# Attention stage of a fused transformer block: three orders changed on ScalarE and TensorE

## The chip, the cores and the metric

The kernel runs on one core of a Trainium2 chip. The metric is the time on the device of one execution, in microseconds (us). The engines are named as in the profile: PE is TensorE (matmuls; PEld are its weight loads), ACT is ScalarE, DVE is VectorE, POOL is GpSimd, SP is SyncE, which issues the DMAs.

## The reference

Eight images are cut into 36 patches each and embedded into 192 features; 512 text tokens follow, so that a batch has 548 tokens. Then one attention with three heads of 64 features and a mixture of 16 experts, each on a layer norm and each added to its input:

```
h = concat(patches @ W.T + b, txt)                     # 8 x 548 x 192
x = layernorm(h)
q, k, v = x @ Wq.T, x @ Wk.T, x @ Wv.T                 # 3 heads
s = (q @ k.T) / 8 * decay                              # gamma ** (m - l) for m >= l, else 0
o = softmax(s) @ v
o = (o - mean(o)) / sqrt(var(o) + eps)                 # per batch and head, over tokens and features
h = h + (o * gn_weight + gn_bias) @ Wo.T
h = h + experts(layernorm(h))                          # top 8 of 16 experts, gelu
```

Scores below the diagonal are zero, not masked out, so the softmax counts them too.

## The kernel before

The attention stage is a loop over the eight batches, written out. One turn of it is called a body here, body 0 to body 7, and each engine has its own `body(b, ...)` with its instructions in a fixed order; semaphores are the only link between them. An engine that waits holds up everything behind it in its own list. The bodies overlap: body b finishes head 2 of batch b-1 (called t), runs batch b, adds the projection of batch b-2, and prepares x of batch b+1. Behind the bodies comes the expert stage, some two thirds of the time.

TensorE multiplies float32 values as pairs of a rounded part ("hi") and a remainder ("lo"). So a PSUM result is copied twice: ACT rounds it (`copy`, L694) and DVE subtracts (`sub`, L1090). PSUM has eight banks, all of which are shared by turns; most waits in the bodies keep an engine from a bank that another must still read.

What a body does, by engine:

- PE: `qk` (L1501) makes q and k of heads 0 and 1 and then both of head 2 from x, in three tiles (PSUM banks 4 and 5, 1 and 2, 6 and 7) of five passes each. Three passes take the first 128 features of x (`xa_hi`, `xa_lo`), two take the last 64 (`xb`, hi and lo above one another). Then `probs_transpose(t, 2)` (L1589) transposes head 2's probabilities of the batch before, in four groups; `scores_pair` (L1537) makes the scores of heads 0 and 1, `attend(t, 2)` (L1617) multiplies the transposed probabilities with v, `scores_third` makes the scores of head 2, `values` v, and `project(b - 2)` (L1574) the output projection, from body 2 on. Then come transposes and attend of head 0, transposes of head 1, `x_transpose(b + 1)` (L1484, both 128-column chunks, five transposes each), attend of head 1, and `gn_sums`.
- ACT: `qk_round` (L745) copies q, k and head 2's q and k; `o_copy` (L795) copies an attend's output and sums it, `square` (L808) sums its squares, `exps` (L761) are the exponentials of a head, tile by tile, `v_copy` (L752), `pt_copy` (L779) the transposed probabilities, group by group, `x_hi` (L737) the chunks of x.
- DVE: `qk_rest` (L1111) the remainders of q and k, the statistics of batch b+2 (L1044), `apply_decay` (L1119, line L1127) scales the scores of a head, finds each row's maximum and signals the exponentials, `normalise` (L1136) makes the denominators (L1141 on) and scales the probabilities (L1149). The order is: decay of heads 0 and 1, `normalise` of head 0, decay of head 2, `normalise` of head 1, `add_attention` (L1158, line L1165, three additions), `x_ext` (L1095, line L1099: row sums that are appended to x in PSUM), `x_lo`, `normalise` of head 2.
- POOL: the layer norm of the next x (`norm_next`, L566, lines L573 and L575), the split of a share of w1 (L589, L592) and the group norm of o, whose sums it gets from `gn_totals` on ACT.

Bank use around the change: chunk 0 of x goes to banks 1 and 2, chunk 1 to 6 and 7. The projection uses banks 2, 3 and 7, which the three additions read in that order. v comes through banks 7, 3 and 4, so the projection waits for v's second copy. Head 1's transposed probabilities use 6, 0, 3 and 5.

Of the kernel before, what the change touches and what calls it, by code (L numbers as in the profile page):

```python
# [32 lines left out]
P = 128  # L33
# [117 lines left out]
def nth(b, per, k):  # L151

    return b * per + k


def early_fusion(nc, first_patches, patches, txt, tok_w, tok_b, gammas, gn_w, gn_b, attn_w, w1, w2, out):
# [9 lines left out]
    with ctx:  # L166
# [523 lines left out]
        def _(sc_eng):  # L690
# [167 lines left out]

            def body(b, tail, later, more, ahead):
                t = b - 1  # L860
                qk_round(b, 0)
                qk_round(b, 1)
                if tail:
                    o_copy(t, 1, O_BANKS[1])
                qk_round(b, 2)
                if tail:
                    pt_copy(t, 2, (0, 1))
                qk_round(b, 3)
                if tail:
                    pt_copy(t, 2, (2, 3))  # L870
                a.wait_ge(qk_hi, nth(b, 5, 4))
                copy(k2_hi[0:HD, :], k2_hi[HD:P, :]).then_inc(qk_hi, 1)
                if tail:
                    square(t, 0)
                if not more:
                    second_norm(0)
                exps(b, 0, (0, 1))
                if not tail:
                    a.wait_ge(emb_done, 3)
                    embedded(emb[0:HD, 1, IMG:B * IMG], ps[0:HD, IMG_REST, 0:(B - 1) * IMG], 1).then_inc(emb_copied, 1)  # L880
                exps(b, 0, (2, 3, 4))
                v_copy(b, (0,))
                exps(b, 1, (0,))
                v_copy(b, (1,))
                exps(b, 1, (1,))
                v_copy(b, (2,))
                exps(b, 1, (2, 3, 4))
                if tail:
                    o_copy(t, 2, O_BANKS[2])
                    square(t, 1)  # L890
                pt_copy(b, 0)
                if more:
                    exps(b, 2, (0, 1))
                    pt_copy(b, 1)
                    x_hi(b + 1, 0)
                    o_copy(b, 0, O_BANKS[0])
                    x_hi(b + 1, 1)
                    if tail:
                        gn_totals(t)
                    exps(b, 2, (2, 3, 4))  # L900
                else:
                    x2_round(0, 0, LAST_X2[0])
                    exps(b, 2, (0,))
                    pt_copy(b, 1, (0, 1))
                    x2_round(0, 1, LAST_X2[1])
                    pt_copy(b, 1, (2, 3))
                    o_copy(b, 0, LAST_O[0])
                    logits_exp(0)
                    exps(b, 2, (1, 2, 3, 4))
                    comb_copy(0, LAST_X2[1])  # L910
                    o_copy(b, 1, LAST_O[1])
                    gn_totals(t, LAST_GN[t])
# [530 lines left out]
        def _(pe):  # L1443
# [37 lines left out]

                return aw_hi[:, 0, c0:c1], aw_lo[:, 0, c0:c1], aw_hi[:, 1, c0:c1], aw_lo[:, 1, c0:c1]

            def x_transpose(b):  # L1484
                if isinstance(b, int) and b == 0:
                    pe.wait_ge(first_normed, 2)
                else:
                    pe.wait_ge(xn_ready, nth(b - 1, 1, 1))
                    if b >= 2:
                        pe.wait_ge(o_copied, nth(b - 2, 3, 3))  # L1490
                for c in range(2):
                    if c == 0 and b >= 3:
                        pe.wait_ge(wo_added, nth(b - 3, 3, 3))
                    if c == 1 and b:
                        pe.wait_ge(pt_copied, nth(b - 1, 4 * H, 4 + 1))
                    for I in range(NT):
                        bank, at = (X_BANKS[c], I * P) if I < NT - 1 else (X_BANKS[c] + 1, 0)
                        last = pe.transpose(ps[:, bank, at:at + P], xn[:, I, c * P:(c + 1) * P], ident[:, :])
                    last.then_inc(xt_done, 1)

            def qk(b, tail):  # L1501
                for i in range(3):
                    tile, bank = i, QK_BANKS[i]
                    if i == 0 and not tail:
                        pe.wait_ge(aw_lo_ready, 1)
                    if i == 0 and tail:
                        pe.wait_ge(o_copied, nth(b - 1, 3, 1))
                        pe.wait_ge(pt_copied, nth(b - 1, 4 * H, 4 * 2))
                    ah, al, bh, bl = weights(tile * P, (tile + 1) * P)

                    passes = ((ah, xa_hi, xt_hi, 1), (al, xa_hi, None, 0), (ah, xa_lo, xt_lo, 1), (bh, xb, xt_lo, 2), (bl, xb, None, 0))
                    for p, (w, x, written, k) in enumerate(passes):
                        if i == 0 and written:
                            pe.wait_ge(written, nth(b, 2, k))
                        for n in range(2):
                            last = mm(ps[:, bank + n, 0:HALF], w, x[:, n * HALF:(n + 1) * HALF], p == 0, p == len(passes) - 1)
                    last.then_inc(qk_done, 1)

            def values(b):
                ah, al, bh, bl = weights(QK_W, QK_W + V_W)  # L1520
# [169 lines left out]
            def body(b, tail, later, more, ahead):  # L1690
# [37 lines left out]
                if not more:  # L1728
                    pe.wait_ge(pt_copied, nth(b, 4 * H, 2))
                    x2_transpose(0, 0, LAST_X2[0])  # L1730
                attend(b, 0, O_BANKS[0])
                probs_transpose(b, 1, (0, 1))
                if not more:
                    pe.wait_ge(wo_added, nth(b - 2, 3, 3))
# [7 lines left out]
                    pe.wait_ge(o_copied, nth(t, 3, 3))  # L1742
                probs_transpose(b, 1, (3,))
                if more:
                    x_transpose(b + 1)
                    attend(b, 1, O_BANKS[1])
                else:
                    logits(0, LAST_X2[1])
# [123 lines left out]
```

## Time and profile before

| | |
|---|---|
| median of 3 runs | 754.36 us (753.82 to 755.44) |
| the profiled execution | 754.77 us |
| its span, first to last instruction | 753.0 us |
| mean granted clock of PE | 0.999 of full speed |
| PE, DVE, ACT, POOL busy | 716.2, 556.5, 486.7, 159.5 us |

Times in the rows count from the start of the span. A line of a timeline shows the start, how long the instruction or the run of like instructions took, the engine and line, the operation with output and input, and in brackets the idle time of the engine just before it with what ended it. Instructions on one engine overlap a little: the next one can start before the one ahead is done. The chain that ended last is followed back from the last instruction, at each step to what released it.

### The profile page before, as it was taken

The page shows a single profiled execution, that of the slowest core. Times are in us where ns is not written, and L with a number is a line of the kernel's source. Part 1 is how long each engine was busy: PE and PEld are TensorE (multiplying, and loading weights), DVE is VectorE, ACT ScalarE, POOL GpSimd, SP SyncE. Part 2 cuts the span into 40 slices and gives each one's busy share as a digit, 9 for nine tenths or more (in the row PEclk, how much of TensorE's full clock was granted, in tenths as well). Part 3 has the DMA queues.
Part 4 walks back from the last instruction along what each step waited for, and adds up shares of the span by engine and source line. Part 5 has one row for each costly group of instructions (what it writes and reads, how often), then busy time and mean ns, then how long its engine had stood idle before and what let it go on. Part 6 is the DMA issues. An engine that isn't in the chain of part 4 may idle for free.

```text
span 753.0 us, 13065 instructions
## 1 busy us (share of the span) xinstructions
PE 716.2 (95%) x4205; PEld 597.7 (79%) x4205; DVE 556.5 (74%) x1528; ACT 486.7 (65%) x1133; POOL 159.5 (21%) x282
## 2 busy tenths in 40 slices
PE   5988999999999898999999999999999999999997
PEld 4767888888888677887877887887887887888896
DVE  6887878777866677777777777777777777777675
ACT  2678898888898856455655655655655655655653
POOL 3062555564561773000000000000000000000000
PEclk9999999999999999999999999999999999999999
DMA  6700010110212443542463462563663553551432
GB/s 198 213 23 1 24 44 4 43 45 21 88 45 65 135 139 87 116 120 76 101 165 75 104 168 71 117 150 77 120 147 75 130 140 73 120 150 43 100 84 53
DMA packets 124356, 70.57 MB, mean 94 GB/s; under 512 B 85792, under 2 KB 104288, under 8 KB 124288
## 3 DMA queue, kind: packets, MB, share of 16 engines
q1 hardware_dynamic: 124288, 69.74, 37.5%
q8 instruction: 33, 0.54, 0.3%
q14 instruction: 35, 0.29, 0.2%
HBM read 58.65 MB, written 10.63 MB: 92 GB/s over the span
## 4 chain that ended last, share of the span: by engine, by line
PE 68%; ACT 15%; DVE 9%; issue 3%; DMA 2%; SPq 2%; DVEq 1%; POOL 1%; POOLq 1%
PE ps L1445 65%; ACT pr L774 5%; ACT ot L803 3%; ACT pt L694 2%; PE ps L1594 2%; DVE sc L1127 1%; ACT k_hi L694 1%; DVE st L1044 1%; DMA gate<-comb_dram 1%; ACT v L694 1%; DMA pat<-patches 1%; ACT squares L812 1%; DVE ps L1099 1%; DVE xb L1090 1%; DVE k_lo L1090 1%
## 5 line engine op out<-in xcount | busy, mean ns | idle before, releaser
L928 ACT ACTIVATE act<-ps 128x512 f32<-128x512 f32 (+1 forms) x216 | 124.5, 577 | 188.9 <-PE ps L1445 187.3
L1334 DVE TENSOR_TENSOR act<-act,gate 128x512 f32<-128x512 f32 (+1 forms) x216 | 145.3, 673 | 104.5 <-ACT act L928 80.7
L1445 PE MATMUL ps<-x,w_hi 128*128 128x512 f32 (+1 forms) x648 | 214.5, 386 | 0.9 <-ACT act L928 0.8
L1445 PE MATMUL ps<-x,w_lo 128*128 128x512 f32 (+1 forms) x432 | 165.3, 383 | 0.0
L1090 DVE TENSOR_TENSOR act_lo<-act,act_hi 128x512 fp32r<-128x512 f32 (+1 forms) x216 | 145.4, 673 | 0.2
L1445 PEld LDWEIGHTS ps<-x,w_hi 128*128 128x128 f32 x648 | 120.5, 188 | 27.1 <-ACT act L928 2.0
L694 ACT ACTIVATE act_hi<-act 128x512 fp32r<-128x512 f32 (+1 forms) x216 | 130.3, 603 | 5.3 <-DVE act L1334 4.5
L1445 PEld LDWEIGHTS ps<-x,w_lo 128*128 128x128 f32 x432 | 81.2, 188 | 16.7
L1445 PE MATMUL ps<-act_hi,w_hi 128*128 128x512 f32 (+1 forms) x216 | 83.3, 386 | 3.9 <-DVE act_lo L1090 3.7
L555 POOL TENSOR_TENSOR rstdb<-vepsb,neg_half 128x4 f32<-128x4 f32 x9 | 9.6, 1072 | 361.9 <-DVE vepsb L1193 361.9
L1445 PE MATMUL ps<-act_hi,w_lo 128*128 128x512 f32 (+1 forms) x216 | 83.2, 385 | 0.0
L1445 PE MATMUL ps<-act_lo,w_hi 128*128 128x512 f32 (+1 forms) x216 | 83.2, 385 | 0.0
L1445 PE MATMUL ps<-act_lo,w_r 128*128 128x512 f32 (+1 forms) x216 | 82.4, 382 | 0.0
L1445 PE MATMUL ps<-act_hi,w_r 128*128 128x512 f32 (+1 forms) x216 | 81.5, 377 | 0.0
L774 ACT ACTIVATE pr<-sc,nm 128x580 f32<-128x580 f32 (+4 forms) x120 | 66.6, 559 | 7.0 <-DVE nm L1134 7.0
L1445 PEld LDWEIGHTS ps<-act_hi,w_hi 128*128 128x128 f32 x216 | 40.6, 188 | 15.0 <-DVE act_lo L1090 6.4
L1127 DVE CUSTOM_DVE_ANT_0 sc<-ps,decay 128x548 f32<-128x548 f32 (+4 forms) x120 | 49.3, 453 | 1.5 <-PE ps L1445 1.2
L1594 PE MATMUL ps<-ident,pr 128*128 128x128 f32 (+1 forms) x360 | 45.2, 274 | 4.9 <-DVE mx L1127 2.2
L694 ACT ACTIVATE pt<-ps 128x384 f32<-128x384 f32 (+3 forms) x120 | 47.2, 470 | 4.1 <-PE ps L1594 3.1
L1445 PEld LDWEIGHTS ps<-act_hi,w_r 128*128 128x128 f32 x216 | 40.6, 188 | 9.0
L1445 PEld LDWEIGHTS ps<-act_lo,w_r 128*128 128x128 f32 x216 | 40.4, 187 | 9.0
L1445 PEld LDWEIGHTS ps<-act_lo,w_hi 128*128 128x128 f32 x216 | 40.4, 187 | 8.0
(185 smaller groups left out, 1195.0 us busy)
## 6 DMA issues: line engine op xcount, KB each, us to landing
gate<-comb_dram SPq DMA_DIRECT2D x128, 256.0 KB, 4.2
w_raw<-w SPq DMA_DIRECT2D x16, 384.0 KB, 3.8
h_dram<-h SPq DMA_DIRECT2D x8, 384.0 KB
res<-h_dram SPq DMA_DIRECT2D x8, 384.0 KB, 3.9
rb<-h_dram SPq DMA_DIRECT2D x48, 64.0 KB, 2.6
out<-rb SPq DMA_DIRECT2D x48, 64.0 KB, 1.9
x_dram<-xn_t SPq DMA_DIRECT2D x24, 96.0 KB, 2.4
gate<-comb_dram SPq DMA_DIRECT2D x16, 144.0 KB, 3.1
```

The costliest lines, as they stand in the source:

```text
L555: pool.tensor_tensor(rs[:, :], ve[:, :], neg_half[:, 0:n], ALU.pow)
L694: return a.activation(dst, src, ACT.Copy)
L774: last = a.activation(pr[s][:r, cols], sc[s][:r, cols], ACT.Exp, bias=nm[s][:r, I:I + 1], accum_out=row_sum[s][:r, I:I + 1])
L803: last = a.activation(ot[b % 2][p:p + HD, hh // 2, at:at + n], ps[HD * half:HD * half + HD, bank, 0:n], ACT.Copy, accum_out=gsums[b % 2][p ...
L812: last = a.activation(squares[:r, :], ot[t % 2][:r, i, :], ACT.Square, accum_out=gsums[t % 2][:r, i, 2:3])
L928: a.activation(act[j % 3][:, 0:n], ps[:, up_bank(j), 0:n], ACT.Gelu_apprx_tanh).then_inc(gelu_done, 1)
L1044: dve.bn_stats(s6[:rows(I), I, :], tokens(h, b, I))
L1090: return dve.tensor_tensor(dst, src, hi, ALU.subtract)
L1127: dve.tensor_tensor_reduce(out=sc[s][:r, OFF[I]:OFF[I] + n], in0=psf[:r, at:at + n], in1=decay[:r, hh, 0:n], scale=1.0 / 8, scalar=0.0 if ...
L1334: dve.tensor_tensor(act[j % 3][:, 0:n], act[j % 3][:, 0:n], gate[e % 4][:, 0:n], ALU.mult).then_inc(gated, 1)
L1445: return pe.matmul(dst, w, x, start=start, stop=stop)
L1594: return pe.transpose(ps[:n, bank, at:at + P], pr[s][:, src:src + n], ident[:, :])
```

## The change

On ACT, the copy of head 1's output of the batch before moves from between k and head 2's q to the head of the body; head 2's copy and its square move from behind head 1's exponentials to behind the first exponential of head 0; and the first chunk of the next x is copied after two of the four groups of head 1's transposed probabilities and not after all four. On PE, the transposes of x's chunk 0 move ahead of head 1's transposes, so they wait only for the first of the three additions, and chunk 1 stays where it was; `qk` takes the three passes over x's first 128 columns for the first two tiles, and then the two remaining passes of both.

```diff
--- before.py
+++ after.py
@@ -858,10 +858,10 @@
 
             def body(b, tail, later, more, ahead):
                 t = b - 1
+                if tail:
+                    o_copy(t, 1, O_BANKS[1])
                 qk_round(b, 0)
                 qk_round(b, 1)
-                if tail:
-                    o_copy(t, 1, O_BANKS[1])
                 qk_round(b, 2)
                 if tail:
                     pt_copy(t, 2, (0, 1))
@@ -874,7 +874,11 @@
                     square(t, 0)
                 if not more:
                     second_norm(0)
-                exps(b, 0, (0, 1))
+                exps(b, 0, (0,))
+                if tail:
+                    o_copy(t, 2, O_BANKS[2])
+                    square(t, 1)
+                exps(b, 0, (1,))
                 if not tail:
                     a.wait_ge(emb_done, 3)
                     embedded(emb[0:HD, 1, IMG:B * IMG], ps[0:HD, IMG_REST, 0:(B - 1) * IMG], 1).then_inc(emb_copied, 1)
@@ -885,14 +889,12 @@
                 exps(b, 1, (1,))
                 v_copy(b, (2,))
                 exps(b, 1, (2, 3, 4))
-                if tail:
-                    o_copy(t, 2, O_BANKS[2])
-                    square(t, 1)
                 pt_copy(b, 0)
                 if more:
                     exps(b, 2, (0, 1))
-                    pt_copy(b, 1)
+                    pt_copy(b, 1, (0, 1))
                     x_hi(b + 1, 0)
+                    pt_copy(b, 1, (2, 3))
                     o_copy(b, 0, O_BANKS[0])
                     x_hi(b + 1, 1)
                     if tail:
@@ -1481,40 +1483,52 @@
 
                 return aw_hi[:, 0, c0:c1], aw_lo[:, 0, c0:c1], aw_hi[:, 1, c0:c1], aw_lo[:, 1, c0:c1]
 
-            def x_transpose(b):
-                if isinstance(b, int) and b == 0:
+            def x_transpose(b, chunks=(0, 1)):
+                if 0 not in chunks:
+                    pass
+                elif b == 0:
                     pe.wait_ge(first_normed, 2)
                 else:
                     pe.wait_ge(xn_ready, nth(b - 1, 1, 1))
                     if b >= 2:
                         pe.wait_ge(o_copied, nth(b - 2, 3, 3))
-                for c in range(2):
+                for c in chunks:
                     if c == 0 and b >= 3:
-                        pe.wait_ge(wo_added, nth(b - 3, 3, 3))
+                        pe.wait_ge(wo_added, nth(b - 3, 3, 1))
+                    elif c == 0 and b == 1:
+                        pe.wait_ge(embt_copied, 3)
                     if c == 1 and b:
                         pe.wait_ge(pt_copied, nth(b - 1, 4 * H, 4 + 1))
+                        if b >= 3:
+                            pe.wait_ge(wo_added, nth(b - 3, 3, 3))
                     for I in range(NT):
                         bank, at = (X_BANKS[c], I * P) if I < NT - 1 else (X_BANKS[c] + 1, 0)
                         last = pe.transpose(ps[:, bank, at:at + P], xn[:, I, c * P:(c + 1) * P], ident[:, :])
                     last.then_inc(xt_done, 1)
 
             def qk(b, tail):
-                for i in range(3):
-                    tile, bank = i, QK_BANKS[i]
-                    if i == 0 and not tail:
-                        pe.wait_ge(aw_lo_ready, 1)
-                    if i == 0 and tail:
-                        pe.wait_ge(o_copied, nth(b - 1, 3, 1))
-                        pe.wait_ge(pt_copied, nth(b - 1, 4 * H, 4 * 2))
-                    ah, al, bh, bl = weights(tile * P, (tile + 1) * P)
-
-                    passes = ((ah, xa_hi, xt_hi, 1), (al, xa_hi, None, 0), (ah, xa_lo, xt_lo, 1), (bh, xb, xt_lo, 2), (bl, xb, None, 0))
-                    for p, (w, x, written, k) in enumerate(passes):
+                def passes(i, which):
+
+                    ah, al, bh, bl = weights(i * P, (i + 1) * P)
+                    every = ((ah, xa_hi, xt_hi, 1), (al, xa_hi, None, 0), (ah, xa_lo, xt_lo, 1), (bh, xb, xt_lo, 2), (bl, xb, None, 0))
+                    for p in which:
+                        w, x, written, k = every[p]
                         if i == 0 and written:
                             pe.wait_ge(written, nth(b, 2, k))
                         for n in range(2):
-                            last = mm(ps[:, bank + n, 0:HALF], w, x[:, n * HALF:(n + 1) * HALF], p == 0, p == len(passes) - 1)
-                    last.then_inc(qk_done, 1)
+                            last = mm(ps[:, QK_BANKS[i] + n, 0:HALF], w, x[:, n * HALF:(n + 1) * HALF], p == 0, p == len(every) - 1)
+                    return last
+
+                if tail:
+                    pe.wait_ge(o_copied, nth(b - 1, 3, 1))
+                    pe.wait_ge(pt_copied, nth(b - 1, 4 * H, 4 * 2))
+                else:
+                    pe.wait_ge(aw_lo_ready, 1)
+                passes(0, (0, 1, 2))
+                passes(1, (0, 1, 2))
+                passes(0, (3, 4)).then_inc(qk_done, 1)
+                passes(1, (3, 4)).then_inc(qk_done, 1)
+                passes(2, (0, 1, 2, 3, 4)).then_inc(qk_done, 1)
 
             def values(b):
                 ah, al, bh, bl = weights(QK_W, QK_W + V_W)
@@ -1729,6 +1743,8 @@
                     pe.wait_ge(pt_copied, nth(b, 4 * H, 2))
                     x2_transpose(0, 0, LAST_X2[0])
                 attend(b, 0, O_BANKS[0])
+                if more:
+                    x_transpose(b + 1, (0,))
                 probs_transpose(b, 1, (0, 1))
                 if not more:
                     pe.wait_ge(wo_added, nth(b - 2, 3, 3))
@@ -1742,7 +1758,7 @@
                     pe.wait_ge(o_copied, nth(t, 3, 3))
                 probs_transpose(b, 1, (3,))
                 if more:
-                    x_transpose(b + 1)
+                    x_transpose(b + 1, (1,))
                     attend(b, 1, O_BANKS[1])
                 else:
                     logits(0, LAST_X2[1])
```

## Rows read from the trace of the kernel before

**Rows 1.** busy time on the page: engine, busy us (share of the span), instructions

```profile
PE 716.2 (95%) x4205; PEld 597.7 (79%) x4205; DVE 556.5 (74%) x1528; ACT 486.7 (65%) x1133; POOL 159.5 (21%) x282
```

**Rows 2.** chain that ended last: start us, us, what, bodies 1 and 7

```profile
54.63 0.64 PE ps L1594 x4
...
55.90 0.63 ACT k_hi L694
...
221.43 0.62 ACT k_hi L694
```

**Rows 3.** timeline of PE, body 3 and the start of body 4: start us, us, what [idle <-releaser]

```profile
120.54 0.27 PE L1445 MATMUL ps<-aw_hi,y 128*128 128x192 f32 x1
...
123.21 1.80 PE L1594 MATMUL ps<-ident,pr 128*68 128x128 f32 x15
...
125.48 1.79 PE L1445 MATMUL ps<-pt,v 68*64 68x292 f32 x18 [0.48 <-ACT pt L694]
...
128.88 1.25 PE L1498 MATMUL ps<-ident,xn 128*128 128x128 f32 x10
...
133.41 0.53 PE L1445 MATMUL ps<-xb,aw_hi 128*128 128x274 f32 x2 [0.37 <-DVE xb L1090]
```

**Rows 4.** timeline of ACT, body 3 and the start of body 4

```profile
115.04 0.78 ACT L774 ACTIVATE pr<-sc,nm 128x580 f32<-128x580 f32 x1 [0.96 <-DVE nm L1134]
...
116.69 0.21 ACT L771 ACTIVATE zero_score<-nm 128x5 f32<-128x5 f32 x1 [0.78 <-DVE nm L1134]
...
118.70 0.19 ACT L774 ACTIVATION_READ_ACCUMULATOR pr<-sc,nm 36x1 f32 x1
...
119.76 0.48 ACT L694 ACTIVATE v<-ps 128x384 f32<-128x384 f32 x1
...
122.58 0.41 ACT L803 ACTIVATE ot<-ps 64x292 f32<-64x292 f32 x1
...
123.60 0.66 ACT L812 ACTIVATE squares<-ot 64x548 f32<-64x548 f32 x1
...
124.37 1.92 ACT L694 ACTIVATE pt<-ps 68x512 f32<-68x512 f32 x5
...
126.17 0.79 ACT L774 ACTIVATE pr<-sc,nm 128x580 f32<-128x580 f32 x1
...
130.36 0.65 ACT L694 ACTIVATE xa_hi<-ps 128x580 fp32r<-128x580 f32 x1 [0.56 <-DVE ps L1099]
...
138.87 0.62 ACT L694 ACTIVATE k_hi<-ps 64x548 fp32r<-64x548 f32 x1
```

**Rows 5.** timeline of DVE, body 3 and the start of body 4

```profile
113.96 0.73 DVE L1127 CUSTOM_DVE_ANT_0 sc<-ps,decay 128x548 f32<-128x548 f32 x1
...
118.97 0.16 DVE L1141 TENSOR_TENSOR den<-zero_score,lower_count 128x5 f32<-128x5 f32 x1
...
126.43 0.55 DVE L1165 TENSOR_TENSOR h<-ps,h 128x384 f32<-128x384 f32 x1
...
133.97 0.17 DVE L1141 TENSOR_TENSOR den<-zero_score,lower_count 128x5 f32<-128x5 f32 x1 [0.61 <-ACT pr L774]
...
136.32 0.73 DVE L1090 TENSOR_TENSOR q_lo<-ps,q_hi 128x548 fp32r<-128x548 f32 x1
...
141.69 0.73 DVE L1127 CUSTOM_DVE_ANT_0 sc<-ps,decay 128x548 f32<-128x548 f32 x1
```

**Rows 6.** timeline of ACT, body 7

```profile
229.85 0.47 ACT L694 ACTIVATE v<-ps 128x384 f32<-128x384 f32 x1
...
234.46 1.92 ACT L694 ACTIVATE pt<-ps 68x512 f32<-68x512 f32 x5
```

**Rows 7.** timelines of DVE and POOL, body 0, and of POOL, body 4

```profile
50.73 0.73 DVE L1141 TENSOR_TENSOR den<-zero_score,lower_count 128x5 f32<-128x5 f32 x1 [0.55 <-ACT pr L774]
...
49.46 1.98 POOL L592 TENSOR_TENSOR w_lo<-w_raw,w_hi 128x384 fp32r<-128x384 f32 x2
...
146.09 0.45 POOL L575 COPY xn<-xn 128x320 f32<-128x320 f32 x1
```


## The prediction

> **What bounds the kernel now.** I read the page's busy shares, the chain that ended last, then the timelines of PE, DVE and ACT over one body. PE is busy for 95% of the span [rows 1], which looks like a kernel bound by the tensor engine. In the attention stage it isn't: the chain [rows 2] passes from engine to engine, and PE's timeline of body 3 shows gaps, 0.48 before head 0's attend (an ACT copy was late) and 0.37 inside the q and k product, where the second half of x was late [rows 3]. The change touches only this stage, eight bodies; the expert stage behind it stays as it is. So I count bodies. ACT's copy of head 2's k recurs in each: at 55.90 in body 1 and 221.43 in body 7 [rows 2], so bodies 1 to 6 take 165.53 from one copy to the next, 27.59 each.
>
> Body 3 is my model. T is the start of head 0's first decay pass, 113.96; the next body's is at 141.69, 27.73 later [rows 5].
>
> **Body 3 with the change.** The path that I find deciding, step by step:
>
> 1. The first exponential starts at T+1.08 and takes 0.78 [rows 4, 5]: T+1.86.
> 2. Here the change puts head 2's output copy, 1.02 from its start to its square's, and that square, 0.66 [rows 4]: T+3.54. Before, ACT stood idle here for 0.78 and went on at 116.69, T+2.73 [rows 4]. So 0.78 of the 1.68 fills idle time, and the other exponentials come 0.81 later. On ACT this is paid back, since the same 1.68 is gone ahead of head 0's transposed copies.
> 3. The rest of head 0's exponentials, 116.69 to 118.89, take 2.20 [rows 4], and 0.04 later DVE starts the denominators: T+5.78, before T+5.01 [rows 5].
> 4. DVE runs from there to the adding of the projection without idle time, 118.97 to 126.43, 7.46 [rows 5]: T+13.24. The delay of head 0's denominators is passed on in full to head 2's decay, head 1's probabilities and the adding. The first of the three additions takes 0.55 [rows 5]; with 0.03 for the signal, T+13.82.
> 5. PE now meets a wait that it didn't have there: x's first five transposes write a bank which that addition must have read. PE itself could be there earlier. Its projection waits for the second copy of v, which began 3.07 after 116.69 and took 0.48 [rows 4], so now T+7.09; the projection takes 2.67 (120.54 to 123.21) and head 0's transposes 1.80 [rows 3], and attend 1.79: about T+13.4. The wait is some 0.45. Behind it on PE stand head 1's transposes, its attend, the group sums and the next q and k.
> 6. Five transposes, 0.58 (ten take 1.25 [rows 3]), then four of head 1's, which with the signal take 0.67 when begun from idle (0.64 [rows 2]): ACT's first copy at T+15.07. Before it would have come right behind DVE's probabilities.
> 7. ACT is then busy throughout: five copies, 1.80 (124.37 to 126.17), and from the first copy of x to the denominators of head 2, 3.61 (130.36 to 133.97) [rows 4, 5]. The new order inside this (x between the copies) changes no total. T+20.48.
> 8. Denominators to q's remainder, 2.35 [rows 5]: T+22.83. The remainder takes 0.73, 0.05 with the signal: T+23.61.
> 9. Four transposes of head 2 and their copy, to the copy of head 2's k: 1.27, as between 54.63 and 55.90 [rows 2]: T+24.88. In body 3 q's remainder started at 136.32 and that copy at 138.87, 2.55 [rows 4, 5]; now 2.05. This half microsecond is the gain of copying head 1's output before q instead of between k and the second q.
> 10. From that copy to the next decay, 138.87 to 141.69, 2.82 [rows 4, 5]: T+27.70.
>
> So a body takes 27.70 against 27.73. What step 2 gives away (0.8 on DVE) and what steps 5 and 6 add is about what steps 7 and 9 give back. The gap inside q and k does close: PE begins them at some T+18.7 and ends near T+22.6 (estimates from the transposes above), with x's second half there in time; but head 2's transposes wait for the probabilities at T+22.83 anyway, and for q's remainder. That is what is late next. The order of passes itself I cost at nothing, the same 30 instructions; its cover is the 0.2 until T+22.83, and without it, it would cost what it overruns.
>
> **The other bodies.** Body 1 projects nothing, so nothing is added and x's transposes fit ahead of head 1's probabilities: step 6 starts from T+13.24 and reaches ACT at T+13.94 instead of 15.07. It takes 26.57. With five bodies of 27.70 that makes 165.07 for bodies 1 to 6, -0.46 against 165.53. Measured by the body that I traced, the five gain 0.03 each, which with body 1's 1.13 makes -1.2. I take -0.7, between them: body 6 is shorter than body 3 in either kernel, as it takes statistics of four tiles and not five ahead of its decay. In body 0 the second half of head 1's copies (half of 1.80) now stands between x's two copies, and the denominators at 50.73 come 0.85 later; but they were held there until 51.46 [rows 7], so that 0.1 to 0.9 remains, of which I take 0.3. In body 7 ACT has no idle time to fill: head 2's copy and square push v's second copy from 229.85 to 231.53, done at 232.00; the projection, 2.67, and four transposes, 0.67, lead to 235.37, where ACT copied at 234.46 [rows 6]: +0.9, with nothing behind it until the expert stage but this chain.
>
> Nothing that moves issues a DMA. SP's queue waits in the bodies for the split of w1, which POOL does after head 1's probabilities, 0.8 later and still far from needed.
>
> **Sum:** 0.3 - 0.7 + 0.9 = +0.5. The profiled execution took 754.77 (span 753.0 and 1.77 around it) and would take 755.3; it lies 0.41 above the median of the runs, 754.36. So 754.9.
>
> **Rivals.** *Faster, 752.1.* PE's reading is right: the 0.37 gap goes from bodies 2 to 7, six times, -2.2, because DVE's addition comes in time and PE goes through. It decides if the first addition ends before T+13.4, 0.4 earlier than I sum. For it: PE is at 95% [rows 1], and DVE's path leads PE's by those 0.4 only, in a sum of ten terms. Against it: DVE's 7.46 has no idle time to lose. The Trainium skill (Perfetto Trace Analysis, Identifying the Most-Contended Engine) says to improve the engine with the highest occupancy, but calls matmul occupancy a bad measure of it. By its first half this rival wins; the gaps of rows 3 bear out the second.
>
> *Slower, 758.2.* Head 0's denominators move into POOL's work. In body 0 denominators took 0.73 and ended at 51.46, as POOL's two subtractions did at 51.44 [rows 7]; a free one takes 0.17 [rows 5]. Held by 0.56 in bodies 1 to 6, that is +3.4. It decides if POOL still makes the next x at T+5.78. Before, it ended at 146.54, T+4.85 of body 4 [rows 7]; its start hangs on the group sums, read some 0.47 later (20.48 against 133.97, T+20.01), so about T+5.3: a margin of 0.45. The Trainium skill (SBUF — State Buffer, Who interferes with whom) states that a vector instruction with two SBUF inputs and a GpSimd one that reads SBUF exclude each other for the whole instruction. The 51.44 and 51.46 agree.
>
> **Numbers.** Forecast 0.6, faster rival 0.25, slower rival 0.15. A run can tell about 0.2%, 1.5 us, from no change. An error of 0.3 in a body, six times, is 1.8, so of the forecast's 0.6 I put 0.45 within 0.2%, 0.06 below and 0.09 above: faster 0.31, same 0.45, slower 0.24. The range takes in the faster rival with some room and most of the way to the slower one: 751.4 to 757.4.
>
> **What would show it.** Right: head 0's denominators near T+5.8 behind ACT; PE idle before x's first transposes, released by the addition; no idle time within q and k; body 1 about 26.6, bodies 2 to 5 near 27.7. Wrong: PE goes from attend into x's transposes without waiting, bodies of 27.3 or less; or denominators of 0.7, ending with a POOL instruction.

## The result, and the profile after

| | before | after |
|---|---|---|
| median of nine runs each | 754.61 us | 757.51 us (756.61 to 760.95) |
| ratio after to before | | 1.0038, 95% interval 1.0020 to 1.0056 |
| profiled execution | 754.77 us | 760.83 us |
| its span | 753.0 us | 759.0 us |
| mean granted clock of PE in it | 0.999 | 0.993 |

The change makes the kernel slower by 0.38%, 2.9 us; 754.9 was forecast. The profiled execution of after lies 3.3 above its median and that of before close to its own, so the two traces are 6.0 apart. The medians and ratios of the experiments leave out one execution each of e7, e9 and e10, which took 1172.92, 1005.17 and 1415.02 us. I go through the traces first and then say which part of the 6.0 is the change's own.

Body 3 of the kernel after, PE's timeline (start, duration, what, idle time before it and what ended that):

```profile
122.06 0.33 PE L1447 MATMUL ps<-aw_hi,y 128*128 128x192 f32 x1 [0.55 <-issue]
...
128.67 0.74 PE L1506 MATMUL ps<-ident,xn 128*128 128x128 f32 x5 [0.35 <-DVE h L1167]
...
137.83 2.06 PE L1608 MATMUL ps<-ident,pr 128*68 128x128 f32 x15 [0.28 <-DVE pr L1151]
```

DVE's timeline of the same body, after:

```profile
114.78 0.73 DVE L1129 CUSTOM_DVE_ANT_0 sc<-ps,decay 128x548 f32<-128x548 f32 x1
...
120.50 0.17 DVE L1143 TENSOR_TENSOR den<-zero_score,lower_count 128x5 f32<-128x5 f32 x1 [0.53 <-ACT pr L774]
...
127.98 1.27 DVE L1167 TENSOR_TENSOR h<-ps,h 128x384 f32<-128x384 f32 x3
...
135.28 0.17 DVE L1143 TENSOR_TENSOR den<-zero_score,lower_count 128x5 f32<-128x5 f32 x1 [0.61 <-ACT pr L774]
...
137.72 0.73 DVE L1092 TENSOR_TENSOR q_lo<-ps,q_hi 128x548 fp32r<-128x548 f32 x1
...
142.59 0.73 DVE L1129 CUSTOM_DVE_ANT_0 sc<-ps,decay 128x548 f32<-128x548 f32 x1
```

ACT's, after:

```profile
116.63 0.39 ACT L803 ACTIVATE ot<-ps 64x292 f32<-64x292 f32 x1
...
118.29 0.19 ACT L771 ACTIVATE zero_score<-nm 128x5 f32<-128x5 f32 x1
...
129.88 1.06 ACT L694 ACTIVATE pt<-ps 68x512 f32<-68x512 f32 x3 [1.04 <-PE ps L1608]
...
139.76 0.62 ACT L694 ACTIVATE k_hi<-ps 64x548 fp32r<-64x548 f32 x1
```

T is 114.78 here. Against [rows 3 to 5] one sees the moved copy begin right behind the first exponential (116.63), head 0's other exponentials go on 0.78 later relative to T (118.29, T+3.51, before T+2.73), head 0's denominators wait for ACT (120.50), and the addition come at T+13.20 instead of T+12.47. PE's two gaps of [rows 3] are gone. New ones stand before the projection, 0.55 (v's second copy ended 0.11 before it, at 121.95; the profile shows no releaser and puts it down to "issue"), and before x's transposes, 0.35, ended by the addition. The table of PE's waits says the same for the whole run. Before:

```profile
PE ps L1445 <- ACT pt L694: 6.5, 12, 1.2
...
PE ps L1445 <- DVE xb L1090: 3.0, 8, 0.5
```

and after (us in total, times, longest):

```profile
PE ps L1447 <- issue: 4.9, 6, 1.6
...
PE ps L1506 <- DVE h L1167: 2.2, 5, 0.7
...
PE ps L1608 <- DVE pr L1151: 1.9, 7, 0.6
PE ps L1608 <- ACT v L694: 1.8, 1, 1.8
...
PE ps L1447 <- ACT pt L694: 0.5, 1, 0.5
```

The waits of 6.5 and 3.0 are all but gone, 9.0 less together. But others have come in their place: 4.9 before the projection in bodies 2 to 7, 2.2 for the addition, and for the probabilities and for v 1.9 and 1.8 where the same table of before has 1.0 and 0.7, 9.1 more together. In bodies 2 to 6 PE idles for 7.1 us before (130.30 busy of 137.43) and for 7.4 after (131.27 of 138.63). So the gaps have moved and not closed. PE's share is still 95%:

```profile
PE 722.3 (95%) x4205; PEld 602.1 (79%) x4205; DVE 556.8 (73%) x1528; ACT 486.6 (64%) x1133; POOL 157.2 (21%) x282
```

So the whole bodies have to be measured, not the waits that a change aims at. The first decay passes of bodies 1, 2 and 7 start at 58.72, 86.26 and 223.69 before, and at 58.87, 87.05 and 225.68 after. Body 1 took 28.18 instead of 27.54, and bodies 2 to 6 took 138.63 instead of 137.43. Body 1 shows something that no row of before has. PE's timeline there, after:

```profile
67.27 0.60 PE L1608 MATMUL ps<-ident,pr 128*68 128x128 f32 x4 [1.83 <-ACT v L694]
68.50 1.92 PE L1608 MATMUL ps<-ident,pr 128*68 128x128 f32 x11 [0.63 <-DVE mx L1129]
70.35 2.90 PE L1447 MATMUL ps<-pt,v 68*64 68x292 f32 x18
```

PE's work and granted clock by stretches, after (stretch, its length, busy, clock, DMA share, GB/s):

```profile
68.00:69.00 1.00, 0.50 (x5) 1.00 0.00 0
...
69.50:70.50 1.00, 1.00 (x7) 0.50 0.00 0
...
73.00:74.00 1.00, 1.00 (x13) 1.00 0.00 0
...
247.00:250.00 3.00, 3.00 (x14) 0.50 0.38 129
294.50:297.50 3.00, 2.99 (x7) 0.50 0.24 83
```

An attend that takes 1.79 elsewhere [rows 3] took 2.90, because the clock fell to 0.50, the 1.2 GHz level, behind 1.83 and 0.63 of idle time on PE. It was there again from 247 and from 294.5. In the profiled execution of before the clock is at 1.00 in every stretch up to 740. The chain that ended last runs through the slowed instructions, so here the clock costs time; after:

```profile
68.50 1.92 PE ps L1608 x11
70.42 2.83 PE ps L1447 x15
```

Body 7 is later too. PE's first matmul of the router's logits behind it, before:

```profile
240.94 1.51 PE L1445 MATMUL ps<-rw,x 128*128 128x32 f32 x12 [0.72 <-DVE x L1090]
```

and after, with the start of the projection:

```profile
234.18 0.33 PE L1447 MATMUL ps<-aw_hi,y 128*128 128x192 f32 x1 [1.64 <-issue]
...
244.02 1.51 PE L1447 MATMUL ps<-rw,x 128*128 128x32 f32 x12 [0.72 <-DVE x L1092]
```

The logits start 17.25 behind the body's first decay before, and 18.34 after.

### The profile page after: what moved, and what is told of

It is laid out like the page before. It is cut to its first block, busy times and chain, and to the rows that moved or that the text cites. A ratio compares the mean times of both kernels' runs of the same rounds, so it can differ in the third digit from the quotient of the medians.

```text
span 759.0 us, 13078 instructions
## 1 busy us (share of the span) xinstructions
PE 722.3 (95%) x4205; PEld 602.1 (79%) x4205; DVE 556.8 (73%) x1528; ACT 486.6 (64%) x1133; POOL 157.2 (21%) x282
## 4 chain that ended last, share of the span: by engine, by line
PE 67%; DVE 14%; ACT 9%; issue 4%; DMA 3%; SPq 2%; DVEq 1%; ACTq 0%
PE ps L1447 65%; ACT pr L774 4%; DVE pr L1151 3%; ACT pt L694 2%; DVE sc L1129 2%; DMA gate<-comb_dram 2%; PE ps L1608 2%; ACT ot L803 1%; DVE st L1046 1%; DVE act L1336 1%; DVE act_lo L1092 1%; DVE q_lo L1092 1%; DMA pat<-patches 1%; PE ps L1506 1%; ACT xb L694 1%
## 5 line engine op out<-in xcount | busy, mean ns | idle before, releaser
L694 ACT ACTIVATE pt<-ps 128x384 f32<-128x384 f32 (+3 forms) x120 | 49.1, 471 | 21.0 <-PE ps L1608 20.0
L1608 PEld LDWEIGHTS ps<-ident,pr 128*128 128x128 f32 (+1 forms) x360 | 38.8, 132 | 12.3 <-issue 4.5
```

What stands on the lines that cost most here:

```text
L694: return a.activation(dst, src, ACT.Copy)
L1608: return pe.transpose(ps[:n, bank, at:at + P], pr[s][:, src:src + n], ident[:, :])
```

## The experiments

I split the change into four parts: head 1's output copy at the head of ACT's body (A), head 2's copy and square behind the first exponential (B), x's chunk 0 ahead of head 1's transposes, on PE and ACT (C), and the order of passes (D). Two theories stood against each other: that B's delay costs what A gives, as in the prediction's steps, or that the granted clock makes the loss.

The table has the times (ratios to the kernel before, run on the same chip) and, from each profile, the time of body 1 and of bodies 2 to 6, from first decay to first decay. The last column says where the clock was under 1.00 in that profile up to 740, in stretches of ten.

| kernel | parts | median us | ratio (95%) | body 1 | bodies 2 to 6 | clock low at |
|---|---|---|---|---|---|---|
| before | | 754.6 to 755.9 | 1 | 27.54 | 137.43 | nowhere |
| after | A B C D | 757.51 | 1.0038 (1.0020 to 1.0056) | 28.18 | 138.63 | 60 to 80, 240 to 260, 290 to 300 |
| e1 | A C D | 751.12 | 0.9943 (0.9925 to 0.9960) | 27.36 | 135.10 | 60 to 70, 240 to 260 |
| e2 | B | 761.59 | 1.0079 (1.0062 to 1.0097) | 28.68 | 139.54 | 60 to 80, 230 to 250 |
| e3 | A B C D, filled | 756.17 | 1.0005 (0.9993 to 1.0017) | 26.64 | 138.59 | nowhere |
| e4 | A B D | 755.26 | 1.0007 (0.9989 to 1.0024) | 27.31 | 137.14 | 230 to 240 |
| e5 | A D | 752.25 | 0.9956 (0.9939 to 0.9974) | 27.05 | 134.93 | 230 to 250 |
| e6 | A | 751.88 | 0.9948 (0.9927 to 0.9968) | 27.06 | 134.90 | 230 to 250, 290 to 300 |
| e7 | A C D, filled | 752.34 | 0.9964 (0.9937 to 0.9990) | 26.94 | 135.02 | nowhere |
| e8 | none, filled | 756.57 | 1.0009 (0.9992 to 1.0026) | 27.55 | 137.38 | 240 to 250, 290 to 300 |
| e9 | A, half of B, C D | 753.22 | 0.9967 (0.9944 to 0.9990) | 27.40 | 135.55 | 60 to 80, 240 to 260 |
| e10 | A, B elsewhere, C D | 764.30 | 1.0097 (1.0065 to 1.0128) | 27.96 | 141.61 | 60 to 80, 150 to 160, 230 to 250 |

**e1, the change without B.** Edit to the kernel after:

```diff
-                exps(b, 0, (0,))
-                if tail:
-                    o_copy(t, 2, O_BANKS[2])
-                    square(t, 1)
-                exps(b, 0, (1,))
+                exps(b, 0, (0, 1))
@@ behind exps(b, 1, (2, 3, 4))
+                if tail:
+                    o_copy(t, 2, O_BANKS[2])
+                    square(t, 1)
```

> The change without its second part: head 2's copy and square stay behind head 1's exponentials, the rest as changed. Clock theory: the loss of the changed kernel beyond the forecast comes from PE's clock, granted at 0.50 from 69.2 to 72.5 us (body 1) and from 246.7 to 250.2 us (behind body 7), both right after idle time of PE that the later copies of v made. Without the move v's copies are on time, so no 0.50 there. By the forecast's steps the denominators of head 0 are back at T+5.0, the first addition at T+13.05, PE reaches x's first transposes at T+13.3 and ACT head 1's first copy at T+14.5, 0.55 earlier; a body takes 27.15. With six bodies at -0.45, body 0 +0.15 and body 7 near 0: about 751.8 us, faster than both. Rival (x's early transposes are the loss, whatever the clock): bodies of 27.7 or more remain and the time stays at 756 or more.

It is faster than both kernels, by 0.57% against before. DVE's timeline of body 3, T = 112.00:

```profile
112.00 0.73 DVE L1128 CUSTOM_DVE_ANT_0 sc<-ps,decay 128x548 f32<-128x548 f32 x1
...
117.12 0.15 DVE L1142 TENSOR_TENSOR den<-zero_score,lower_count 128x5 f32<-128x5 f32 x1
...
124.58 1.27 DVE L1166 TENSOR_TENSOR h<-ps,h 128x384 f32<-128x384 f32 x3
...
139.12 0.73 DVE L1128 CUSTOM_DVE_ANT_0 sc<-ps,decay 128x548 f32<-128x548 f32 x1
```

The addition is at T+12.58 instead of T+13.20, 0.62 earlier, and the body takes 27.12 instead of 27.81, 0.69 less: what the addition gains arrives at the end in full. The time expected came true; the clock did not stay up, though. In body 1 PE's gaps are as long as in before (0.74 and 0.82), and the clock fell to 0.50 all the same.

**e2, B alone**, put into the kernel before by the reverse edit.

> The kernel before with the second part alone: head 2's copy and square behind the first exponential of head 0. Clock theory: the copies of v are late in bodies 1 and 7 as in the changed kernel, PE idles ahead of head 0's transposes in body 1 and ahead of the projection in body 7, and the granted clock falls to 0.50 behind both. Bodies 2 to 6 keep 27.6: the first addition ends at T+13.8 and in this order no instruction of PE waits for it ahead of head 1's third group of transposes. Together +1 to +1.5 in body 1, +2 in and behind body 7: 757 to 758. Rival (the DVE path through the late denominators is the loss): every body is longer by 0.5 or more and the granted clock stays at 1.00, 757.5 or above with equal shares in the bodies.

It lost 0.79%, more than twice what was expected. In bodies 2 to 6, where its clock was full, it lost 2.1 (139.54 against 137.43), 0.42 a body; the rest came in body 1 (28.68) and from body 7 on, with a low clock at both places. PE in body 3 (T = 115.11), with no part C to wait for the addition:

```profile
122.38 0.33 PE L1446 MATMUL ps<-aw_hi,y 128*128 128x192 f32 x1 [0.54 <-issue]
...
126.85 1.80 PE L1446 MATMUL ps<-pt,v 68*64 68x292 f32 x18
...
130.25 1.25 PE L1499 MATMUL ps<-ident,xn 128*128 128x128 f32 x10
...
134.78 0.52 PE L1446 MATMUL ps<-xb,aw_hi 128*128 128x274 f32 x2 [0.37 <-DVE xb L1091]
```

The projection starts at T+7.27 and not at T+6.58 [rows 3], as v's second copy is late; attend, which before began at T+11.52 behind a wait of 0.48, now begins at T+11.74 without one; x's transposes, T+14.92 before, come at T+15.14. So B has a second path, which the prediction saw only as a term with slack: v's copies.

**e3, the change with PE kept busy.** Transposes that no output needs (33 in all) stand where PE idles in body 1 and before body 7's projection.

```diff
+            def fill(n):
+                for _ in range(n):
+                    pe.transpose(ps[:, 2, 0:P], ident[:, :], ident[:, :])
@@ in body(b, ...)
+                if not more:
+                    fill(14)
+                if tail and not later:
+                    fill(15)
...
+                if tail and not later:
+                    fill(4)
```

> The changed kernel with transposes of the unit matrix into an unused bank where PE idles: 15 and 4 of them around head 0's first group of transposes in body 1, 14 ahead of the projection in body 7. Nothing else is moved, and no instruction is needed by anything. Clock theory: no 0.50 in body 1 and behind body 7. Body 1 then takes 26.6 as the forecast had it, not 28.2, and the stretch from body 7's logits to the first gelu is 1.1 shorter: about 754.8 us. Rival (clock is a symptom, the path through DVE sets body 1): the clock is up, but the body still takes 28 and the time stays at 757.5.

The clock stayed up. PE's timeline of body 1:

```profile
67.32 0.63 PE L1608 MATMUL ps<-ident,pr 128*68 128x128 f32 x4 [0.16 <-ACT v L694]
...
68.59 1.39 PE L1608 MATMUL ps<-ident,pr 128*68 128x128 f32 x11 [0.21 <-DVE mx L1129]
69.91 1.80 PE L1447 MATMUL ps<-pt,v 68*64 68x292 f32 x18
```

The attend is 1.80 again, and body 1 takes 26.64; the prediction's steps gave 26.57. The ratio falls from 1.0038 to 1.0005, and the two intervals do not meet. So the low clock is worth about 0.33% here, 2.5 us, most of the measured loss; by the medians alone (756.17 against 755.14) it would be 0.24%. Bodies 2 to 6 (138.59) stayed as slow as in the kernel after, and body 7 too (logits 18.35 behind its first decay). The expected time, 754.8, was 1.4 too low: it took the clock's cost in the one trace of after, which lies 3.3 above the median, off that median.

**e4, the change without C** (x's chunks together again, on PE and ACT).

```diff
-                if more:
-                    x_transpose(b + 1, (0,))
...
-                    x_transpose(b + 1, (1,))
+                    x_transpose(b + 1)
```

> The change without its third part: both chunks of x are transposed behind head 1's transposes, and ACT copies all four groups ahead of x, as before; head 1's output copied first, head 2's behind the first exponential, and the new order of q and k stay. By the forecast's steps no PE instruction waits for the first addition (T+13.8) before head 1's third group. ACT copies head 1's first group at T+13.9 instead of T+15.07, but then waits for the row sums of x to T+16.4, so the denominators of head 2 come at T+20.0 and not T+20.5: bodies of 27.25 instead of 27.8. Clock theory: the 0.50 stretches in body 1 and behind body 7 stay, as the copies of v are late. Together about 757.5 - 5 x 0.5 = 755. Rival (the head 2 move costs every body through DVE, whatever follows): bodies stay at 27.7 and the time at 757.

The time came out as expected, the same as before within the interval. The bodies did not quite: 27.43 on average in bodies 2 to 6, where 27.25 was expected. And the clock, which was expected to fall in body 1, stayed up there, behind the same idle time as in the kernel after. PE's timeline of body 1:

```profile
66.67 0.60 PE L1607 MATMUL ps<-ident,pr 128*68 128x128 f32 x4 [1.84 <-ACT v L694]
67.90 1.40 PE L1607 MATMUL ps<-ident,pr 128*68 128x128 f32 x11 [0.63 <-DVE mx L1128]
69.23 1.80 PE L1446 MATMUL ps<-pt,v 68*64 68x292 f32 x18
```

C costs 1.5 in bodies 2 to 6 while B is there (138.63 against 137.14), but 0.2 without B (e1's 135.10 against e5's 134.93).

**e5 (A and D) and e6 (A alone)**, e6 being this edit to the kernel before; e5 has the change's new `qk` besides:

```diff
+                if tail:
+                    o_copy(t, 1, O_BANKS[1])
                 qk_round(b, 0)
                 qk_round(b, 1)
-                if tail:
-                    o_copy(t, 1, O_BANKS[1])
```

> The first and the last part of the change alone: head 1's output copied first in the body, and the new order of q and k; head 2's copy and x's transposes as before. By the forecast's steps ACT copies head 1's first group at T+13.9, x at T+16.4, the denominators of head 2 come at T+20.0 and the body takes 27.2 (e1, with x's early transposes as well, took 27.1 to 27.4). So about 751.5, and x's early transposes are worth 0.1 per body or nothing where the first addition comes in time. Rival (the early transposes make e1's gain, by ending the wait for x): bodies of 27.5 or more and 754 or above.

> The kernel before with head 1's output copied first in the body and nothing else. Step 9 theory: this copy between k and the second q is what made the copy of head 2's k late, so it alone takes bodies from 27.6 to 27.2, though PE's gap of 0.37 inside q and k stays: about 751.8. Rival (the gap inside q and k is what counts): the gap is still there, so bodies stay at 27.5 or more, and the time at 754 or above.

Both came out as expected and alike, 2.5 less in bodies 2 to 6. The whole gain of the change lies in these two moved lines; the order of passes adds nothing that shows. ACT's timeline of e6, body 3:

```profile
135.41 0.62 ACT L694 ACTIVATE q<-ps 64x548 fp32r<-64x548 f32 x1 [0.54 <-PE ps L1445]
...
137.01 0.62 ACT L694 ACTIVATE k_hi<-ps 64x548 fp32r<-64x548 f32 x1
```

and PE's:

```profile
124.12 1.79 PE L1445 MATMUL ps<-pt,v 68*64 68x292 f32 x18 [0.47 <-ACT pt L694]
132.05 0.52 PE L1445 MATMUL ps<-xb,aw_hi 128*128 128x274 f32 x2 [0.37 <-DVE xb L1090]
```

The next decay stands 2.82 behind the copy of head 2's k, as in [rows 4, 5], and that copy comes half a microsecond sooner. PE's gaps of [rows 3] are both still there, unchanged, and the body is 27.21 long instead of 27.73. What went is a third gap of PE, which those rows do not show: in before, PE waits in every body for ACT's copy of head 2's transposed probabilities, ahead of the scores of heads 0 and 1. PE's timeline of body 3, before:

```profile
138.99 0.50 PE L1445 MATMUL ps<-k_hi,q_hi 64*128 64x512 f32 x2 [0.49 <-ACT pt L694]
```

In e6 these scores follow the transposes without a gap, and in bodies 2 to 6 PE idles for 4.7 us (130.22 busy of 134.90) where before it was 7.1: the 2.5 that the bodies gained.

**e7 and e8, fillers in e1 and in the kernel before** (7 and 6 in body 1, and 9 more in e8; 7 and 6 behind body 7), as in e3:

```diff
+                if tail and not later:
+                    fill(7)
...
+                if tail and not later:
+                    fill(6)
...
+            fill(7)
...
+            fill(6)
```

> Run e1 (head 2's copy left where it was) with transposes of the unit matrix into an unused bank where PE idles in body 1 (7 ahead of head 0's first group, 6 behind it) and behind body 7 (7 and 6 around head 2's last transposes). Clock theory: e1's stretches at 0.50, 66.3 to 69.7 and 247.2 to 250.4, go; body 1 takes 26.6 to 26.8 instead of 27.36: about 749.5 to 750.3. Rival (a clock at 0.50 in these stretches is hidden by the waits there): 751.1 as e1.

> The kernel before with the same kind of transposes where its PE idles: 7, 6 and 9 around head 0's first transposes and ahead of its attend in body 1, 7 and 6 behind body 7. Clock theory: most runs of the kernel before have a mean clock of 0.996 or less, its profiled run 0.999; filled, nearly all are at 0.998, and the median falls by up to 1 us, to 754.1 to 755. Rival (the lower clock of these runs costs nothing): 755.1, whatever the clock.

Both missed: neither is faster than the kernel that it was made from. In e7's profile the clock stayed up, yet body 1 gained only 0.4 (26.94 against 27.36). In e8's the clock was low at 240 to 250 and 290 to 300, but its fillers behind body 7 run at 248.18 and 250.09, behind the first of these stretches, so e8 does not try whether they would have kept the clock up there. What the low clock costs behind body 7 can be read across all the profiles. From the first matmul of the logits to the first gelu it is 8.96 to 8.97 us in eight of the twelve, but 10.08 in after, 10.11 in e8, 10.15 in e5 and 11.52 in e6, the four in which the clock is low within that stretch. From the 13th gelu to the 17th it is 11.3 to 11.4, but 12.8 to 13.0 in after, e6 and e8, the three with a low clock at 290. In e1 and e9 it fell only behind the first gelu, and the time from the logits to the end, 511.7 and 511.4, is no longer than the 512.1 of before.

**e9 and e10, the path of B's delay.** Both are edits to the kernel after. e9 takes the square back behind head 1's exponentials and leaves the copy:

```diff
                     o_copy(t, 2, O_BANKS[2])
-                    square(t, 1)
...
                 exps(b, 1, (2, 3, 4))
+                if tail:
+                    square(t, 1)
```

e10 moves copy and square to behind head 0's last exponential:

```diff
                 exps(b, 0, (2, 3, 4))
+                if tail:
+                    o_copy(t, 2, O_BANKS[2])
+                    square(t, 1)
                 v_copy(b, (0,))
```

> The changed kernel with only head 2's copy behind the first exponential; its square is back behind head 1's exponentials. From the copy's start to the next instruction behind it is 1.00 on ACT, and 0.78 of idle time stood there, so the other exponentials of head 0 come 0.22 later than in the kernel before and not 0.81. Theory (what the change loses is the delay of head 0's exponentials): of the 3.5 that bodies 2 to 6 lost through moving copy and square (135.10 without that move, 138.63 with it), 0 to 1.0 is left, so 135.1 to 136.1 from body 2's first decay to body 7's, and 751 to 753 in all. Rival (not the length counts, but that a copy stands there at all, between two exponentials and ahead of v's copies): 137 or more, and 755 or more.

> The changed kernel with head 2's copy and square behind the last of head 0's exponentials, ahead of v's first copy. Head 0's denominators are then as early as in the kernel before (T+5.0), but v's second copy comes 1.68 later, near T+7.5. Theory A (the denominators, and through them DVE's path to the first addition, are what costs): bodies 2 to 6 take 135 to 136, and the time is 751 to 753. Theory B (both paths count, the later one sets the time: v's second copy at T+7.5 ends near T+8.0, the projection takes 2.67, transposes 1.80 and attend 1.79, so x's first transposes come at T+14.1 and not at T+13.9): some 28.0 a body, 139 to 141 for bodies 2 to 6, and 757 to 761.

e9 took 135.55 in bodies 2 to 6, inside the theory's 135.1 to 136.1, and 753.22 in all, 0.2 above its 751 to 753: what the block's length leaves of the delay counts, not that a copy stands there. e10, of which three executions count, took 141.61 and 764.30, beyond what theory B gave (139 to 141, 757 to 761). In e10's body 3 (T = 114.53) the denominators are early; DVE:

```profile
119.65 0.15 DVE L1142 TENSOR_TENSOR den<-zero_score,lower_count 128x5 f32<-128x5 f32 x1
```

and PE waits for v's second copy (ACT made it at 122.12):

```profile
122.69 0.33 PE L1446 MATMUL ps<-aw_hi,y 128*128 128x192 f32 x1 [1.43 <-DVE mx L1128]
...
128.88 0.77 PE L1505 MATMUL ps<-ident,xn 128*128 128x128 f32 x5
```

The table of waits names the last decay, L1128, which had ended long before; the matmul starts 0.10 behind the end of that copy. x's transposes start at T+14.35, and not because of the addition. The body takes 28.22, so the path over v's copies sets the time as well as the one over the denominators, whichever is later. The body beyond it, 29.68, had the clock at a mean of 0.63 from 153 to 157, behind 1.42 of idle time at the same wait.

## Why the prediction was wrong

The sum of the prediction against the traces, each minus the kernel before (from the span's start to body 1's first decay; body 1; bodies 2 to 6; body 7 to the logits; the rest). The forecast has -0.7 for bodies 1 to 6 together; I split it by its 26.57 for body 1:

| term | forecast | after | e3, clock kept up |
|---|---|---|---|
| up to body 1 | +0.3 | +0.15 | +0.23 |
| body 1 | -1.0 | +0.64 | -0.90 |
| bodies 2 to 6 | +0.3 | +1.20 | +1.16 |
| body 7 | +0.9 | +1.09 | +1.10 |
| behind it | 0 | +2.92 | +0.61 |
| sum | +0.5 | +6.00 | +2.20 |

**What held.** The steps of body 3, by their times from T: step 2 T+3.51 (forecast 3.54), step 3 T+5.72 (5.78), step 4 T+13.20 (13.24), step 6 T+15.10 (15.07), step 7 T+20.50 (20.48), step 8 T+22.94 (22.83), step 9 T+24.98 (24.88), step 10 T+27.81 (27.70). PE's wait of step 5 is 0.35 here and 2.2 over five bodies, 0.44 each, against 0.45. Body 0 and body 7 came within 0.2. The gap inside q and k closed without a gain, for the reason given: head 2's transposes wait for the probabilities (137.83). Only the projection of step 5 was later than summed, T+7.28 instead of T+7.09, behind a wait of PE for v of 0.55; the wait for the addition came behind it and set the time.

**What failed, first: the clock, in two terms of the sum.** Body 1 was put at -1.0 and what lies behind body 7 at 0. "It takes 26.57" was right as a chain of durations, as e3's 26.64 shows, but the durations were taken at full clock. In the kernel after PE waited 1.83 for a copy of v in that body, which B delays (0.74 in the trace of before), and the instructions behind it ran at the 1.2 GHz level. That cost 1.54 in body 1 (28.18 against 26.64). The prediction carried B's delay of v's copies to the projection, but body 1 has no projection; there it falls on PE as idle time, and I did not look at it. Behind body 7 the trace has +2.92, and e3's +0.61, 2.3 less: from the logits to the first gelu after takes 1.1 longer than e3, from the 13th gelu to the 17th 1.5 longer, and elsewhere 0.3 less. These two stretches of low clock are not shown to come from the change: e8 has both without any part of it, and e6 has them with A alone, while the trace of before happens to have neither. By the ratios of e3 and after, the clock is 0.33 of the 0.38%.

That B brings the low clock is likely, but single traces do not settle it: in e4, which has B, the clock stayed up in body 1 behind the same 1.84 and 0.63, and in e1, without B, it fell behind 0.74 and 0.82. The executions taken together speak for it. The mean clock was 0.989 to 0.994 in all nine of the kernel after and 0.989 to 0.992 in all six of e2, against 0.993 to 0.999 in the six of e1 and 0.992 to 0.999 in 23 of before; e4's twelve lie across both, 0.989 to 0.997.

**Second, a smaller one: the reference for bodies 2 to 6.** Five bodies of 27.70 are 138.50, and 138.63 was measured. But I set them against body 3 alone ("the five gain 0.03 each"; with body 1's 1.13 that makes -1.3, not the -1.2 given) and then took a value between that and another count. In before, bodies 2 to 6 are 27.70, 27.73, 27.54, 27.48 and 26.98; after, 27.73, 27.81, 28.07, 27.48 and 27.54. Bodies 4 and 6 lose 0.53 and 0.56. In body 4 there is a hole of 0.27 inside DVE's decay of head 2, in either kernel. DVE's timeline before:

```profile
150.01 0.59 DVE L1127 CUSTOM_DVE_ANT_0 sc<-ps,decay 128x420 f32<-128x420 f32 x1 [0.27 <-issue]
```

After, the same 0.27 stands before 151.79.

Before, body 4 is shorter than body 3 by 0.19 in spite of it; after, it is longer by 0.26, the hole's own length, presumably because DVE's path now leads. Body 6 is shorter than body 3 "in either kernel", as I wrote, but by 0.75 before and 0.27 after. In body 6 after, the moved copy starts at T+2.07 instead of T+1.85 and the projection at T+7.50 instead of T+7.28; what else takes the other 0.48 was not traced.

**What the sum hid.** Step 9's 0.5 was the whole gain, the third gap of PE, and steps 2 to 6 gave it away. I added them as one change and did not say that a part of it is worth more than the whole: e6 gains 0.52% where the whole loses 0.38%.

**The rivals.** *Faster* needed the addition in time; it was late by the 0.4 forecast. The Trainium skill (Perfetto Trace Analysis, Identifying the Most-Contended Engine) would have one improve the engine with the highest occupancy. These traces do not speak against it, and the prediction was too quick to set the gaps of [rows 3] against it: the two waits of PE that the change addressed fell by 9.0 us together, but others rose by 9.1 and the time rose, while e6 won its 0.5 a body by closing the third gap of PE. The section's other half, that matmul busy time is no good measure of how close the kernel is to its roofline, is not put to the test here. *Slower by POOL's lock* did not happen: the denominators took 0.17 at 120.50, and POOL's last copy of x, from 119.50 on, had taken 0.45 and ended at 119.95. That is a margin of 0.55 where 0.45 was worked out. The rule of the Trainium skill that was named for it (SBUF — State Buffer, Who interferes with whom) was not put to the test by that. The slower outcome had a chance of 0.24, but for this mechanism and for errors of size; the clock was not among the cases, and the range ended 0.1 below the median.

## What to carry to other kernels

Price each moved block by itself: here one of four parts made the whole gain, one took more than that away, and their sum looked like no change. Add up all the idle time of an engine, before and after: here the gaps that were aimed at closed, and others of the same length opened. Ahead of an instruction that an engine chain waits for, fill only as much idle time as there is (0.78), and follow every consumer behind it, since the later of two paths decides. When a delay lengthens an idle stretch of TensorE, look at the granted clock behind it, and compare stages with their own counterpart instead of with one model stage.

## What was unexpected of the hardware

The granted clock falls to 0.50 in a kernel whose PE is busy for 95% of the span. It followed idle stretches of PE of 1.83 and 0.63 in the kernel after, of 1.42 in e10, and of 0.74 and 0.82 in body 1 of e1. PE's timeline there:

```profile
64.85 0.60 PE L1607 MATMUL ps<-ident,pr 128*68 128x128 f32 x4 [0.74 <-ACT v L694]
66.27 2.53 PE L1607 MATMUL ps<-ident,pr 128*68 128x128 f32 x11 [0.82 <-DVE mx L1128]
```

In e6's profile the same two stretches, 0.75 and 0.82, left the clock at 1.00, as they did in the profile of before. In e4's profile even 1.84 and 0.63 left it at 1.00. So the idle time alone does not say whether it falls; what else decides is open. It varies from run to run of one kernel too: of 30 runs of before on one chip, the two with a mean clock of 0.999 took 752.87 and 753.89 and the three at 0.991 took 756.79 to 758.10, though the fastest of the 30, 752.80, was at 0.994. Where in the kernel the clock is low matters as well: in e1 and e9 a low stretch behind the first gelu cost nothing that shows, and one execution of e3 with a mean clock of 0.948 took 756.29, as much as those at 0.998. A single profile of such a kernel can be a microsecond or more away from the next for this reason alone.
